# Filled narrow tiles, values in fours and the second norm's statistics on ScalarE in a gated attention and FP4 feed-forward block

### Which function is being tuned?

```python
def _layernorm(x):  # axis -1
    return (x - mean(x)) / sqrt(var(x) + 1e-5)

Q, K, V = _layernorm(x) @ W_q.T + b_q, ctx @ W_k.T + b_k, ctx @ W_v.T + b_v
attn = softmax(Q @ K.T / 4) @ V                    # per head, 16 wide
x = x + tanh(g_xattn) * (attn @ W_o.T + b_o)
xq = fp4_quant_dequant(_layernorm(x))              # scales of blocks of 16
h = silu(xq @ q(w_gate).T) * (xq @ q(w_up).T)      # q: the same FP4
x = x + tanh(g_ffn) * (fp4_quant_dequant(h) @ q(w_down).T)
```

### What does the change do?

- The 64-row tile of the down product is filled: the lower half holds hidden highs above a copy of them, against weight highs above weight lows, and a second matmul holds the hidden lows above zeros. Two matmuls with 128 rows stand for three with 64.
- `mparts` has 128 columns, of which 48 are used.
- The values of a batch are one run of 32 matmuls, with 5 buffers `pr` for 3.
- The first norm is written in place in `x_in`, and `c_in` has one buffer for two.
- The second norm's sums and sums of squares come from ScalarE (`sums`, `squares`), its mean and scale from GpSimd, and VectorE's `statistics_x1` goes.
- All engines' lists and the order of transfer issues are new, and the pipeline has 8 iterations behind the groups for 9. (The lists are left out below but for parts of ScalarE's.)

```diff
-DEPTH = 9
+DEPTH = 8
-PR_BUFS = 3
+PR_BUFS = 5
...
-        c_in = sb("c_in", [P, 2, BATCHES, D])
+        c_in = sb("c_in", [P, BATCHES, D])
...
-        mparts = sb("mparts", [P, BATCHES, MAX_ROWS, HEADS], BF16)
+        mparts = sb("mparts", [P, BATCHES, P // HEADS, HEADS], BF16)
...
             def load_x(g):
-                wait_from(sp, xn_ready, 2 * (g - 1))
+                wait_from(sp, xnT_ps, g - 1)
...
             def load_c(g):
-                wait_from(sp, cT_ps, g - 1)
-                sp.dma_start(c_in[:, g % 2], c_g[g]).then_inc(ctx_loaded[g % 2], 16)
+                wait_from(sp, cT_ps, g)
+                sp.dma_start(c_in[:], c_g[g]).then_inc(ctx_loaded, 16)
...
+            def minus_mean(g, sums, minus, summed, steps):
+                pool.wait_ge(summed, 4 * g + 2)
+                nc.gpsimd.tensor_scalar(minus[:], sums[:], -1.0 / D, None, ALU.mult).then_inc(steps, 1)
+
+            def scale_of_squares(g, squares, var, minus, rs, sh, summed, steps, applied):
+
+                pool.wait_ge(summed, 4 * g + 4)
+                nc.gpsimd.tensor_scalar(var[:], squares[:], 1.0 / D, LN_EPS, ALU.mult, ALU.add).then_inc(steps, 1)
                 wait_from(pool, applied, 2 * g)
...
+            def sums(g, x, scrap, total, summed, steps, transposed):
+
+                wait_from(act, steps, 4 * (g - 1) + 1)
+                wait_from(act, transposed, g)
+                for b in range(BATCHES):
+                    nc.scalar.activation(scrap[:, b], x[:, b], ACT.Identity, accum_out=total[:, b:b + 1]).then_inc(summed, 1)
+
+            def squares(g, x, scrap, total, minus, summed, steps):
+
+                act.wait_ge(steps, 4 * g + 1)
+                for b in range(BATCHES):
+                    nc.scalar.activation(scrap[:, b], x[:, b], ACT.Square, bias=minus[:, b:b + 1], accum_out=total[:, b:b + 1])\
+                        .then_inc(summed, 1)
...
+                if c == 2:
+                    nc.scalar.activation(hqT[0][LAST:P, KF - 1, :], hidden_psum(c, KF - 1, 1)[0:LAST, 0], ACT.Identity).then_inc(hqT_hi, 1)
...
             def exponential(g, q):
                 n = 8 * g + q
                 act.wait_ge(st_ps, n + 1)
-                wait_from(act, pv_ps, (n - PR_BUFS) // 2 + 1)
+                wait_from(act, pv_ps, (n - PR_BUFS) // 4 + 1)
...
+                if (g := group(it, 5)) is not None:
+                    act.wait_ge(x1_ready, g + 1)
+                    sums(g, x1[:, g % X1_BUFS], xn2, sum2, ln2, ln2_scale, xqT_ps)
...
+                if (g := group(it, 0)) is not None:
+                    normalise(x_in[:, g % 2], x_in[:, g % 2], ln1_scale, rstd, shift, g, xnT_ps, xn_ready)
...
-            def statistics_x1(g):
-                dve.wait_ge(x1_ready, g + 1)
-                statistics(x1[:, g % X1_BUFS], stats2, ln2, g)
-                aggregate(stats2, mv2, ln2, ln2_scale, g)
-
...
-                lhs = [[t[0:(P if k < KF - 1 else LAST), k, b * SEQ:(b + 1) * SEQ] for k in range(KF)] for t in hqT]
-                rhs = [[t[0:(P if k < KF - 1 else LAST), k, :] for k in range(KF)] for t in wdT]
-                product(bank(DN)[:, b * D:(b + 1) * D], lhs, rhs).then_inc(down_ps, 1)
+                dst = bank(DN)[:, b * D:(b + 1) * D]
+                for part in range(2):
+                    pe.matmul(dst, hqT[part][:, KF - 1, b * SEQ:(b + 1) * SEQ], wdT[0][:, KF - 1, :], start=(part == 0), stop=False)
+                lhs = [[t[:, k, b * SEQ:(b + 1) * SEQ] for k in range(KF - 1)] for t in hqT]
+                rhs = [[t[:, k, :] for k in range(KF - 1)] for t in wdT]
+                product(dst, lhs, rhs, False).then_inc(down_ps, 1)
...
-                pe.transpose(pv_bank[0:MAX_ROWS * HEADS, 0:SEQ // 2].bitcast(BF16), mparts[:, b].rearrange("p t h -> p (t h)"),
+                pe.transpose(pv_bank[:, 0:SEQ // 2].bitcast(BF16), mparts[:, b].rearrange("p t h -> p (t h)"),
                              identb[:]).then_inc(mT_ps, 1)
...
-            def values(g, pair):
-                b = pair // 2
-                pe.wait_ge(p_ready, 8 * g + 2 * pair + 2)
-                if pair == 0:
+            def values(g, b):
+                pe.wait_ge(p_ready, 8 * g + 4 * b + 4)
+                if b == 0:
...
-                for q in (2 * pair, 2 * pair + 1):
-                    q4 = q % 4
+                for q4 in range(4):
                     for i in range(4):
```

More of the change, by code:

```diff
@@ L94, in flamingo_block @@
         shift = sb("shift", [P, BATCHES])
[L95 to L96 removed]
+        sum2 = sb("sum2", [P, BATCHES])
+        squares2 = sb("squares2", [P, BATCHES])
         var_e2 = sb("var_e2", [P, BATCHES])
@@ L142, in flamingo_block @@
         w_lo = sem("w_lo")
+        w_zero = sem("w_zero")
         setup_fill = sem("setup_fill")
@@ L147, in flamingo_block @@
         x_loaded = [sem(f"x_loaded{i}") for i in range(2)]
-        ctx_loaded = [sem(f"ctx_loaded{i}") for i in range(2)]
+        ctx_loaded = sem("ctx_loaded")
         ln1 = sem("ln1")
@@ L234, in flamingo_block @@
                 (6, gu_read, 4, 2),
+                (1, xnT_lo, 1, 1),
                 (6, gu_read, 4, 3),
@@ L238, in flamingo_block @@
                 (8, o_ready, 1, 1),
-                (1, xnT_lo, 1, 1),
                 (6, gu_read, 4, 4),
+                (4, attn_ready, 2, 1),
                 (7, hqT_lo, 4, 1),
-                (1, qf_ready, 4, 4)]
-        OT0, HT1, KP, OT1, XQT, VP, AT, HT2, GU0, GU1, OP, GU2, GU3, GU4, CT, DN, XNT, GU5, HT0, QP = range(20)
+                (1, qf_ready, 4, 4),
+                (1, kf_ready, 4, 4),
+                (4, attn_ready, 2, 2),
+                (5, xqT_lo, 1, 1),
+                (7, hqT_lo, 4, 2),
+                (7, hqT_lo, 4, 4),
+                (1, v_ready, 1, 1)]
+        AT, GU0, GU1, OP, GU2, XNT, GU3, GU4, CT, DN, GU5, OT0, HT0, QP, KP, OT1, XQT, HT1, HT2, VP = range(20)
         GU_USE = [GU0, GU1, GU2, GU3, GU4, GU5]
@@ L271, in weight_tiles @@
             tiles = []
-            for i, (w, src) in enumerate(((wqT, x_in[:, 0]), (wkT, x_in[:, 1]), (wvT, c_in[:, 0]), (woT, c_in[:, 1]))):
+            for i, (w, src) in enumerate(((wqT, x_in[:, 0]), (wkT, x_in[:, 1]), (wvT, c_in[:]), (woT, wo_in))):
                 b = ring[:, i, :].rearrange("p (k t) -> p k t", k=KD)
-                tiles.append((lambda part, w=w: w[part][:], b, P,
+                tiles.append(([(w[0][:], b)], [(w[1][:], w[0][:], b)],
                               [(b[:, k, t * P:(t + 1) * P], src[:, t, k * P:(k + 1) * P]) for k in range(KD) for t in range(KD)],
@@ L280, in weight_tiles @@
                     b = ring[:, len(tiles) % 4, :]
-                    tiles.append((lambda part, k=k, col=col, w=w: wguT[part][:, k, col:col + w], b[:, 0:w], P,
+                    hi, lo = (wguT[part][:, k, col:col + w] for part in range(2))
+                    tiles.append(([(hi, b[:, 0:w])], [(lo, hi, b[:, 0:w])],
                                   [(b[:, t * P:(t + 1) * P], gu[:, col // P + t, k * P:(k + 1) * P]) for t in range(w // P)],
@@ L285, in weight_tiles @@
                 for k, n, rows_ in hidden_tiles(k0 // 2):
-                    b = ring[:, len(tiles) % 4, :].rearrange("p (k t) -> p k t", k=2)
-                    tiles.append((lambda part, k=k, n=n: wdT[part][:, k:k + n, :], b[:, 0:n, :], rows_,
-                                  [(b[0:rows_, kk, t * P:(t + 1) * P], down_in[:, t * F + (k + kk) * P:t * F + (k + kk) * P + rows_])
+                    b = ring[:, len(tiles) % 4, :].rearrange("p (k t) -> p k t", k=2)[0:rows_, 0:n]
+                    hi = wdT[0][0:rows_, k:k + n, :]
+                    lo = wdT[1][:, k:k + n, :] if rows_ == P else wdT[0][LAST:P, k:k + n, :]
+                    tiles.append(([(hi, b)], [(lo, hi, b)],
+                                  [(b[:, kk, t * P:(t + 1) * P], down_in[:, t * F + (k + kk) * P:t * F + (k + kk) * P + rows_])
                                    for kk in range(n) for t in range(KD)],
@@ L306, in _ @@
                 sp.dma_start(x_in[:, i], rows(w)).then_inc(w_loaded, 16)
-            for i, w in enumerate((w_v, w_o)):
-                sp.dma_start(c_in[:, i], rows(w)).then_inc(w_loaded, 16)
+            sp.dma_start(c_in[:], rows(w_v)).then_inc(w_loaded, 16)
+            sp.dma_start(wo_in, rows(w_o)).then_inc(w_loaded, 16)
             gu = gu_in.rearrange("p (t d) -> p t d", d=D)
@@ L378, in _ @@
             for it in range(ITERS):
[L379 to L384, removed]
+                if (g := group(it, 0)) is not None:
+                    load_x(g)
                 if (g := group(it, 2)) is not None:
                     send_k(g, 0)
+                if (g := group(it, 2)) is not None:
+                    send_k(g, 1)
                 if (g := group(it, 2)) is not None:
@@ L398, in _ @@
                     load_ops(g)
+                if (g := group(it, 8)) is not None:
+                    store(g)
                 if (g := group(it, 0)) is not None:
                     load_c(g)
```

(266 more changed lines are left out.)

81 lines of the change are left out of this document (28 added, 53 removed).

### What did one profiled run look like?

The page is one execution under the profiler, slowest core; times in us unless marked ns, Lnnn a source line. Parts: engine busy times, 40 slices in busy tenths (PEclk is TensorE's granted clock), DMA queues, the critical chain, the costliest instruction groups (busy, mean ns, idle before and its releaser), DMA issues. The chain is left out here.

```text
span 2038.2 us, 50187 instructions
## 1 busy us (share of the span) xinstructions
PE 1930.9 (95%) x18360; PEld 1682.5 (83%) x18360; DVE 1817.0 (89%) x3118; ACT 1240.5 (61%) x2772; POOL 1273.5 (62%) x1740
## 2 busy tenths in 40 slices
PE   1579999999999999999999999999999999999996
PEld 1457888888888888888888888888888888888875
DVE  6248999999999999999999999999999999999986
ACT  1356666666666666666666666666666666666541
POOL 2236766766676667667666766676676667666541
PEclk9689999999999999999999999999999999999997
DMA  2566556655655565566556545655564565456300
GB/s 86 111 132 124 112 111 121 123 115 111 127 119 111 118 126 118 111 121 123 113 113 123 123 110 117 127 115 113 121 123 115 112 126 121 108 118 117 64 22 21
DMA packets 206468, 226.31 MB, mean 111 GB/s; under 512 B 27280, under 2 KB 193680, under 8 KB 193936
## 3 DMA queue, kind: packets, MB, share of 16 engines
q1 hardware_dynamic: 199696, 221.53, 52.3%
q10 hardware_dynamic: 6528, 1.57, 0.4%
HBM read 154.34 MB, written 67.11 MB: 109 GB/s over the span
## 5 line engine op out<-in xcount | busy, mean ns | idle before, releaser
L874 PE MATMUL ring<-wguT,xqT 128*128 128x512 f32 (+1 forms) x2304 | 553.1, 384 | 2.3 <-DVE xqT L694 2.3
L874 PEld LDWEIGHTS ring<-wguT,xqT 128*128 128x128 f32 x2304 | 410.4, 189 | 65.5 <-DVE xqT L694 3.1
L874 PE MATMUL ring<-wdT,hqT 128*128 128x256 f32 (+1 forms) x2304 | 331.6, 293 | 6.8 <-DVE hqT L694 6.8
L584 ACT ACTIVATE pr<-st_bank 128x512 f32<-128x512 f32 x512 | 309.8, 605 | 36.2 <-PE st_bank L937 33.6
L750 DVE TENSOR_REDUCE mneg<-s_bank 128x8 f32<-128x1024 f32 x256 | 306.6, 1198 | 27.2 <-PE s_bank L967 27.0
L874 PEld LDWEIGHTS ring<-wdT,hqT 128*128 128x128 f32 (+1 forms) x2304 | 291.9, 190 | 25.4 <-DVE hqT L694 7.3
L462 POOL TENSOR_TENSOR h<-u,yh 128x192 f32<-128x192 f32 x128 | 85.7, 669 | 226.2 <-DVE u L734 226.0
L937 PE MATMUL st_bank<-qs,ks 99*128 99x128 bf16 x2048 | 202.3, 221 | 15.6 <-DMA qs<-mT 7.7
L458 POOL TENSOR_TENSOR h<-u,yh 128x512 f32<-128x512 f32 x128 | 193.4, 1511 | 27.2 <-DVE u L729 18.2
L937 PEld LDWEIGHTS st_bank<-qs,ks 99*128 99x128 bf16 x2048 | 142.3, 98 | 53.7 <-issue 23.4
L466 POOL TENSOR_SCALAR qx_s<-qx_amax 128x32 f32<-128x32 f32 x64 | 101.8, 1591 | 123.8 <-DVE qx_amax L671 123.8
(11 more groups left out here) (126 smaller groups left out, 4519.4 us busy)
## 6 DMA issues: line engine op xcount, KB each, us to landing
ks<-k_scr SPq DMA_DIRECT2D x384, 128.0 KB, 7.3
q_scr<-qparts SPq DMA_DIRECT2D x384, 64.0 KB
k_scr<-kparts SPq DMA_DIRECT2D x384, 64.0 KB
qs<-q_scr SPq DMA_DIRECT2D x64, 384.0 KB, 4.8
x_in<-in_x_dram SPq DMA_DIRECT2D x64, 256.0 KB, 2.9
c_in<-in_ctx_dram SPq DMA_DIRECT2D x64, 256.0 KB, 8.6
qs<-q_scr SPq DMA_DIRECT2D x64, 256.0 KB, 5.5
x<-in_x_dram SPq DMA_DIRECT2D x64, 256.0 KB, 2.7
```

The source lines that it names most:

```text
L584: nc.scalar.activation(pr[:, n % PR_BUFS], st_bank[:].rearrange("p (h t) -> p h t", h=4), ACT.Exp).then_inc(p_ready, 1)
L874: ins = pe.matmul(dst, lhs[a][k], rhs[b][k], start=(k == 0 and i == 0), stop=(k == n - 1 and i == 2))
```

### How fast was the old version?

| | |
|---|---|
| median of 3 | 2037.91 us (2037.82 to 2042.29) |
| profiled execution | 2040.05 us, span 2038.2 us |
| TensorE busy | 1930.9 us, 95% |
| VectorE busy | 1817.0 us, 89% |
| GpSimd busy | 1273.5 us, 62% |
| ScalarE busy | 1240.5 us, 61% |
| DMA | 226.31 MB, mean 111 GB/s |

### What happened to the run time?

| | before | after |
|---|---|---|
| median of 20 runs | 2039.45 us (2037.55 to 2042.29) | 2059.66 us (2042.66 to 2076.57) |
| profiled execution | 2040.05 us, span 2038.2 us | 2070.01 us, span 2068.2 us |

A forecast was written before the change was run, and what follows sets the result against it. TensorE was taken to set the pace at 29.46 us a group: 1.7 us saved less 0.3 us, net 1.4 us x 64 = 90 us, plus 12 us of fill and drain, so 2038 - 102 = 1936 us, range 1895 to 1985.

The forecast's parts named there:

- TensorE never pauses, so work taken from its stream counts in full: Steady stretch: TensorE busy 400 us of 400, 29.46 us a group; savings count fully until VectorE's 27.6 us, itself lowered, is reached.
- the forecast's net: Per group on TensorE: 1.7 us saved, 0.3 us taken back, net 1.4 us, times 64 groups 90 us.
- Two down batches save 0.84 us: TensorE's down products: 17 full matmuls take 2.08 us where 18 with the 64-row tile take 2.50 us; two batches save 0.84 us.
- the ways into and out of narrow tiles: TensorE's max transposes and value runs: four fewer entries save 0.64 us, ways out an estimated 0.25 us in all.
- VectorE falls to 26.8 us: VectorE loses two statistics of 0.408 us each per group, from 27.6 to 26.8 us, still a little under TensorE.
- The second norm's way over ScalarE and GpSimd costs 0.3 us a group: Second norm goes between ScalarE and GpSimd before VectorE quantises, with about 1 us slack; 0.3 us a group taken back.
- The way to the other side that was named: Statistics chain and single context buffer make VectorE and TensorE wait 2.5 us a group, near 2090 us; slower given 0.05.
- One iteration less saves 12 us of fill and drain: Whole pipeline: one iteration shorter, put at 12 us less fill and drain.

### Why was the prediction wrong?

The forecast was 1936 us; the kernel took 2059.66 us, 0.9% more than before and outside of its range of 1895 to 1985 us.

**The main cause.** The new lists send a 12 KB row of attention maxima while the six 128 KB loads of the keys' operand are on their way, and leave TensorE about 4.2 us of work, for 6.4 us before, between the transpose that makes the row and its first use. The row's last packet comes 3.86 us after the issue, for 2.07 us before; from the start of that transpose to the use it now takes 5.8 us, and TensorE stands still 1.46 us in a group of 29.8 us. Stretches at half clock after these waits take another 0.38 us, which is what is left when the wait is taken out. Together that is more than the 1.53 us that the change takes out of TensorE's work. With the keys' loads left out after the first three groups and every list as it is, the row's last packet came after 1.69 us, the wait was gone and the kernel took 1944.29 us; with the loads in place and only the first use of the row moved some 2.4 us of work further back, it took 1970.14 us. So it took both, the slow transfer and the short distance, to make the wait.

**The keys' loads make the transfer long, though they go by another queue.** The row goes out on ScalarE's queue and the keys' loads on SyncE's, and still the row's first packet moved from 2.74 us to 1.39 us when the loads were left out. The Trainium skill, "DMA: Bandwidth & Descriptors", section "Queues, rings and completion order", says that each DMA engine takes turns, packet by packet, between the queues it has work for; section "Issuing engines are not separate DMA queues" says that transfers issued by different engines share the same 16. The trace agrees on the sharing: a queue of its own did not keep the row clear of the bulk. That the engines take turns packet by packet no run here shows.

**"TensorE never pauses, so work taken from its stream counts in full": the step that failed.** It rested on the trace before, in which TensorE never waits, and was carried over to the new lists. A new order of all lists and transfers makes new distances between a producer, its transfer and its user. The forecast put at nothing the wait for the row, which measured 1.46 us a group, with 0.38 us at half clock behind it. The kernel with the keys loaded only three times shows the rest of the sum: 27.98 us a group, where the forecast's net was 29.46 - 1.4 = 28.06 us. That it comes so near is in part luck: the work taken out was 1.5 us and not 1.7 us, and the 0.3 us counted against it was not paid.

**"Two down batches save 0.84 us": right.** From start to start all down matmuls of a group take 4.17 us for 5.00 us, 0.83 us. For the ways into and out of narrow tiles 0.89 us was counted; what came is the rest of the 1.53 us, 0.70 us, together with whatever else the new order changed. The Trainium skill, "TensorEngine Tiling (Array Packing)", section "Key Properties", says that a change of tiling mode drains TensorE. The trace fits it: from their starts to the next run the two max transposes take 0.10 us a group at 128 columns for 0.34 us at 48. That the 48 columns count as such a mode no run shows.

**"VectorE falls to 26.8 us": right.** With the keys' later loads left out it is busy 384.21 us of 400, 26.9 us of 27.98, and TensorE has no wait for it beyond 0.8 us in 800 us.

**"The second norm's way over ScalarE and GpSimd costs 0.3 us a group": did not happen.** With the keys' later loads left out TensorE is busy 400.00 us of 400. The way to the other side that was named, a slow statistics chain and one context buffer, was the wrong wait; neither shows in the steady stretch of any run.

**"One iteration less saves 12 us of fill and drain": did not happen.** Span less 64 periods is 150 us before and 150 us with the keys' later loads left out; in the kernel after it is 160 us, and there the same wait is 5 to 6 us in three of the first groups. Why the shorter pipeline gave nothing back stays open.

### What carries over to other kernels?

When a change reorders lists or transfers, look up for every small transfer that an engine waits for how much work lies between its issue and its use, and which bulk loads are issued in the few microseconds ahead of it; a spare microsecond before is no promise after. Work saved on the engine that sets the pace is only worth what the next wait leaves: here 1.53 us were saved, 1.46 us were waited for, and 0.38 us more went at half clock. Moving the use further back can be worth more than sending earlier: the first gave back about 90 us, the second 10 us.

### What did the runs show of the hardware?

Sending the row some 0.4 us earlier made its transfer 0.4 us longer. In both orders its last packet came, in the median, 0.2 to 0.3 us behind the end of the loads' last 8 KB packet: behind bulk loads the landing time followed the loads, not the issue.

The wait cost more than its length. One such wait of the kernel after, on TensorE's timeline:

```profile
1793.57 1.08 PE L1000 MATMUL pv_bank<-pr,va 128*32 128x128 f32 x32
1797.38 0.61 PE L984 MATMUL st_bank<-qs,ks 99*128 99x128 bf16 x4 [2.73 <-DMA qs<-mT]
1797.75 2.91 PE L917 MATMUL ring<-cT,wkT 128*128 128x256 f32 x12
1800.45 0.77 PE L967 MATMUL ring<-ident,oT 128*128 128x128 f32 x4
```

The windows around it (granted clock in the third column from the end):

```profile
1793.40:1797.30 3.90, 1.25 (x35) 0.84 (x33) 3.76 (x5) 2.81 (x7) 1.20 (x2) 1.00 1.00 177
1797.40:1800.80 3.40, 3.40 (x18) 3.40 (x19) 0.00 (x0) 0.70 (x2) 0.37 (x1) 0.50 0.28 64
1800.90:1804.30 3.40, 3.40 (x38) 3.38 (x37) 2.93 (x5) 3.38 (x9) 0.82 (x5) 1.00 0.60 184
```

TensorE comes back from the wait at 1.2 GHz, half of its 2.4 GHz, for 3.4 us: the twelve key matmuls take 2.70 us from start to start and not 1.50 us. The trace has eleven such stretches between 250 and 1830 us, each at or just behind one of these waits, and an iteration with one takes about 1.6 us more of work (29.55 for 27.97 us). Eleven times 1.6 us make 0.34 us a group over the 51 periods of the groups 9 to 60, most of the 0.38 us that are left over. With the row evicted and sent ahead of an exponential TensorE's stops sum up to 1.35 us a group, in two pieces, and no stretch at half clock shows between 250 and 1830 us.

The times after are also more uneven: 19 runs spread over 28 us, 20 before over 5 us. That the waits and the clock cause this is not shown.
